# Norm passes and final products in two steps each, sums two steps later, table 1 by GpSimd, MLP tiles reordered

## The edit

In the layers, the two passes of the layer norm, until now both in one step, stand in two (`L2`, then `L3` a step later), and the transposes follow one step later than before. The sums of squares come four steps after `q` instead of two (in the second layer's first window still two). The two final products, of `k` and of `q`, stand in two steps. In the first layer the rotation's table of window 1 is loaded by GpSimd as soon as the last product of full attention is done, instead of by the sync engine after the stores of the first norm. At a layer's end three MLP tiles instead of two stand ahead of the last layer norms, and the tile (3, 0) comes as the last one between them instead of later.

```diff
--- before.py
+++ after.py
@@ -248,7 +248,9 @@
             if t < 2 or (kind, l, t - 2, 0) in self.ended:
                 self.lns.pop(0)
                 s.ex.append(("L2", stage, t))
-                self.push(kind, l, t, 0, now + (2 if t >= 12 and kind == "h" else 6 if kind == "X" and t < 7 else 5 if kind == "X" else 3))
+                if kind == "h":
+                    self.later[now + 1].append(("L3", stage, t))
+                self.push(kind, l, t, 0, now + (2 if t >= 12 and kind == "h" else 6 if kind == "X" and t < 7 else 5 if kind == "X" else 4))
         self.steps.append(s)
         for g in s.done:
             self.ended[self.jobs[g]] = now
@@ -280,7 +282,7 @@
         elif kind in "kq":
             self.later[now + 1].append(("SQ", l, job))
             if kind == "q":
-                self.norms.append((now + 2, l, a, b))
+                self.norms.append((now + (2 if l == 1 and a == 0 else 4), l, a, b))
 
     def closed(self, n, now):
 
@@ -371,7 +373,8 @@
             _, l, w, c = self.norms.pop(0)
             u = len(self.units)
             self.units.append((None, (l, w, c), False, False))
-            self.later[self.now() + 1].append(("F", l, (w, c)))
+            self.later[self.now() + 1].append(("F", l, (w, c, 0)))
+            self.later[self.now() + 2].append(("F", l, (w, c, 1)))
             self.ended[("n", l, w, c)] = self.now()
             self.step(mm, nk=u)
 
@@ -416,22 +419,23 @@
                 self.push("o", l, t, h)
         while self.queue or self.open:
             self.step(8)
-        for cc, b in first[2:4]:
+        for cc, b in first[2:5]:
             self.step(mlp=(l, cc, b))
         for what in ("L1", "LA"):
             for t in range(12, 16):
                 self.later[self.now() + (what == "LA")].append((what, l + 1, t))
         self.step(8)
-        for k, (cc, b) in enumerate(first[4:]):
+        for k, (cc, b) in enumerate(first[5:] + [(3, 0)]):
             if k < 4:
                 self.later[self.now()].append(("L2", l + 1, 12 + k))
+                self.later[self.now()].append(("L3", l + 1, 12 + k))
             self.step(mlp=(l, cc, b))
             if k > 0:
                 self.push("h", l, 11 + k, 0)
                 self.step(8)
         while self.later or self.lns or self.queue:
             self.step(8)
-        rest = [(cc, 3) for cc in range(3)] + [(cc, b) for cc in range(3, NHC) for b in range(4)]
+        rest = [(cc, 3) for cc in range(3)] + [(3, b) for b in range(1, 4)] + [(cc, b) for cc in range(4, NHC) for b in range(4)]
         for cc, b in rest:
             self.step(mlp=(l, cc, b))
         for t in range(NT):
@@ -646,12 +650,12 @@
         m.X2R = [at(35 + 4 * i, D, F32) for i in range(4)]
 
         s.add("D_id", "D_c", "D_cs", "D_bv", "D_cs1", "D_on", "D_tri", "D_x0", "D_x1", "D_x2", "D_x3", "D_x4", "D_x5", "D_x6", "D_x7", "D_qk0", "D_qk1", "D_wv0", "D_wv1", "D_wo", "D_bo",
-              "D_z", "D_lw", "D_lo", "D_lc", "D_sc", "D_tab0", "D_tab1", "D_tab2", "D_xr0", "D_xr1", "D_xr2", "D_xr3",
+              "D_z", "D_lw", "D_lo", "D_lc", "D_sc", "D_tabq", "D_tab0", "D_tab1", "D_tab2", "D_xr0", "D_xr1", "D_xr2", "D_xr3",
               "D_st0", "D_st1", "D_st2", "D_st3", "D_sh0", "D_sh1", "D_sh2", "D_sh3", "D_b2", "D_w10", "D_w11", "D_w12", "D_w13",
               "D_w2", "D_mx0", "D_mx1", "D_mx2", "D_ms0", "D_ms1", "D_ms2", "D_y0", "D_y1", "D_y2", "D_y3",
               "T_tr", "T_pj", "T_qk", "T_av", "T_a", "T_g", "T_w2",
               "S_xt", "S_exp", "S_pj", "S_sq", "S_ri", "S_rc", "S_rs", "S_gg", "S_own", "S_gel", "S_xb",
-              "V_cst", "V_xc", "V_pj", "V_ra", "V_rb", "V_ta", "V_kq", "V_oe", "V_rs", "V_rc", "V_ot", "V_own", "V_g", "V_mv", "V_ln",
+              "V_cst", "V_xc", "V_pj", "V_ra", "V_rb", "V_ta", "V_kq", "V_oe", "V_rs", "V_rc", "V_ot", "V_own", "V_g", "V_mv", "V_ln", "V_lt",
               "V_x0", "V_lb", "V_h2", "V_w2",
               "P_hz", "P_one", "P_kq", "P_sq", "P_ot", "P_xr", "P_xb", "P_tab", "P_ab", "P_own", "P_lone")
         D_x = [s.D_x0, s.D_x1, s.D_x2, s.D_x3, s.D_x4, s.D_x5, s.D_x6, s.D_x7]
@@ -702,7 +706,10 @@
 
         def tab_ready(e, l, w):
 
-            e.wait_ge(D_tab[w], 16 * ((2 * l + 1 + (w == 3)) if w % 2 else l + 1))
+            if l == 0 and w == 1:
+                e.wait_ge(s.D_tabq, 16)
+            else:
+                e.wait_ge(D_tab[w], 16 * ((2 * l + (w == 3)) if w % 2 else l + 1))
 
         def sums_used(e, n):
 
@@ -771,7 +778,7 @@
                 e.wait_ge(s.P_xr, 16)
             else:
                 after_w2(e, 0)
-            for w in (1, 2):
+            for w in range(2 - l, 3):
                 e.dma_start(out=m.TAB[w], in_=dins["xpos"][w]).then_inc(D_tab[w], 16)
             if l == 0:
 
@@ -915,6 +922,7 @@
                             e.dma_start(out=m.LO, in_=dins[f"l{l}_wo"]).then_inc(s.D_lo, 16)
                     elif kind == "W" and b == 1 and a == 15:
                         job_done(e, "W", 0, 15, 1)
+                        e.dma_start(out=m.TAB[1], in_=dins["xpos"][1]).then_inc(s.D_tabq, 16)
                         for w in (1, 2):
                             gpsimd_ones(e, w)
                     if kind == "q" and a == NW - 1 and b == LP - 1:
@@ -1331,6 +1339,8 @@
                         vector_mean(e, a, b, own)
                     elif what == "L2":
                         vector_norm(e, a, b, own)
+                    elif what == "L3":
+                        vector_scale(e, a, b)
                 if st.mlp is not None:
                     l, cc, b = st.mlp
                     i = mtile[l]
@@ -1404,8 +1414,12 @@
             l = stage - 1
             e.wait_ge(s.D_lc, 48 * (l + 1))
             e.wait_ge(s.V_ln, k)
-            e.scalar_tensor_tensor(m.LNT, m.XR[t % 4], mv[t % 4][:, 0:1], m.LG, ALU.subtract, ALU.mult).then_inc(s.V_own, own.up())
-            e.wait_ge(s.V_own, own.n)
+            e.scalar_tensor_tensor(m.LNT, m.XR[t % 4], mv[t % 4][:, 0:1], m.LG, ALU.subtract, ALU.mult).then_inc(s.V_lt, 1)
+
+        def vector_scale(e, stage, t):
+
+            l = stage - 1
+            e.wait_ge(s.V_lt, 16 * l + t + 1)
             if t >= 2:
                 job_done(e, "h", l, t - 2, 0)
             e.scalar_tensor_tensor(m.HB[t % 2], m.LNT, rstd[t % 4], m.LB, ALU.mult, ALU.add).then_inc(s.V_ln, 1)
@@ -1483,13 +1497,13 @@
                     e.wait_ge(s.V_pj, evicted[g][1])
                     e.bn_stats(stats[a % 4][:, 0:6], z).then_inc(s.V_own, own.up())
 
-        def vector_final(e, l, w, c):
+        def vector_final(e, l, w, c, i):
 
             e.wait_ge(s.S_ri, sums_of.index(sum_unit[(l, w, c)]) + 1)
-            for i, dst in enumerate((m.kT[w % 3][c], m.qT[w % 2][c])):
-                r = lrope(l, w, 2 * c + i)
-                e.wait_ge(s.P_ab, r + 1)
-                e.scalar_tensor_tensor(dst, m.RI[:, 512 * i:512 * i + 512], 1e12, m.TR[r % 4], ALU.min, ALU.mult).then_inc(s.V_kq, 1)
+            dst = (m.qT[w % 2][c] if i else m.kT[w % 3][c])
+            r = lrope(l, w, 2 * c + i)
+            e.wait_ge(s.P_ab, r + 1)
+            e.scalar_tensor_tensor(dst, m.RI[:, 512 * i:512 * i + 512], 1e12, m.TR[r % 4], ALU.min, ALU.mult).then_inc(s.V_kq, 1)
 
         def scalar_program(e):
             own = Count()
```

## The program it belongs to

```python
x = layernorm(x + attn(x))          # 16 heads, full attention over 2048 positions
x0 = x
for l in range(2):                  # ffn: two layers
    h = shift_token(x)              # second half of the features, one position later
    q, k, v = split(h @ wqkv[l], 3) # 8 heads of 64
    q = l2norm(q) * qs[l]; k = l2norm(k) * ks[l]
    q, k = rotary_xpos(q, k)
    o = local_attention(q, k, v)    # windows of 512, each with the one before it
    x = x + o @ wo[l]
    h = shift_token(x)
    h = (h - mean(h)) / sqrt(var(h) + 1e-5) * lg[l] + lb[l]
    a, g = split(h @ w1[l] + b1[l], 2)
    x = x + (a * gelu(g)) @ w2[l] + b2[l]
x = layernorm(x0 + x)
```

## The kernel as it stood

| | |
|---|---|
| time, median of 3 runs | 2444.74 us |
| lowest and highest run | 2296.75, 2567.76 us |
| profiled execution: its time | 2300.41 us |
| profiled execution: span of the slowest core | 2298.9 us |
| spans of all cores | 2281.3 to 2298.9 us |
| TensorE (PE) busy | 2064.6 us, 90% |
| VectorE (DVE) busy | 1134.9 us, 49% |
| ScalarE (ACT) busy | 1124.9 us, 49% |
| GpSimd (POOL) busy | 679.1 us, 30% |

### Its profile

How to read it: one execution, slowest core, us unless ns; L and a number is a source line. 1 busy time by engine, 2 the same in 40 slices (tenths; PEclk the granted TensorE clock), 3 DMA queues, 4 the chain that set the end, 5 groups by cost and what they waited for, 6 DMA issues and landing times.

```text
span 2298.9 us, 33402 instructions; the slowest of 8 cores (2281.3 to 2298.9 us)
## 1 busy us (share of the span) xinstructions
PE 2064.6 (90%) x10119; PEld 849.7 (37%) x10320; DVE 1134.9 (49%) x1759; ACT 1124.9 (49%) x1340; POOL 679.1 (30%) x558
## 2 busy tenths in 40 slices
PE   5999999989889778888899999997788889999998
PEld 2323222222223333333444444443333344444443
DVE  5565566555747756776322221115677742222354
ACT  2488889888777247675312211215667532212100
POOL 3243244433434564420110002226442011000453
PEclk9999999999999889999999999999998999999999
DMA  8200010300103240234562214423024356221343
GB/s 226 38 10 1 10 29 19 65 10 1 50 25 111 95 153 28 87 109 145 117 112 37 37 19 109 139 86 117 28 84 111 133 127 116 37 37 19 126 159 128
DMA packets 51929, 177.68 MB, mean 77 GB/s; under 512 B 6704, under 2 KB 7088, under 8 KB 49584
## 3 DMA queue, kind: packets, MB, share of 16 engines
q1 hardware_dynamic: 36640, 124.15, 15.4%
q0 software_dynamic: 15120, 51.39, 13.1%
HBM read 184.95 MB, written 41.95 MB: 99 GB/s over the span
## 4 chain that ended last, share of the span: by engine, by line
PE 71%; DVE 10%; issue 7%; ACT 5%; DMA 3%; POOL 2%; SPq 1%; DVEq 0%; ACTq 0%; POOLq 0%
PE PS L1242 24%; PE PS L1257 13%; PE PS L1119 8%; PE PS L1056 6%; PE PS L1162 5%; PE PS L1154 2%; PE PS L1175 2%; PE PS L1203 2%; PE PS L1199 2%; PE PS L1209 1%; PE PS L1131 1%; DMA spill_x<-ARENA 1%; ACT ARENA L1522 1%; DMA ARENA<-x 1%; DVE ARENA L1431 1%
## 5 line engine op out<-in xcount | busy, mean ns | idle before, releaser
L1522 ACT ACTIVATE ARENA<-PS,gbias 128x1024 bf16<-128x1024 f32 x512 | 552.1, 1114 | 98.8 <-PE PS L1057 97.5
L1242 PE MATMUL PS<-ARENA 128*128 128x512 bf16 x2634 | 586.4, 382 | 6.1 <-DVE ARENA L1350 3.1
L1242 PEld LDWEIGHTS PS<-ARENA 128*128 128x128 bf16 x2688 | 264.6, 99 | 324.0 <-issue 13.7
L1595 ACT ACTIVATE ARENA<-PS,b_s 128x512 f32<-128x512 f32 x168 | 115.2, 687 | 465.0 <-PE PS L1242 464.9
L1350 DVE SCALAR_TENSOR_TENSOR ARENA<-PS,b_s,ARENA 128x512 bf16<-128x512 f32 x168 | 126.1, 750 | 429.6 <-ACT ARENA L1595 429.4
L1119 PE MATMUL PS<-ARENA 128*128 128x512 bf16 x1002 | 302.9, 387 | 13.1 <-ACT ARENA L1522 8.1
L1257 PE MATMUL PS<-ARENA 128*128 128x512 bf16 x1379 | 306.1, 382 | 5.9 <-DVE ARENA L1344 4.4
L1056 PE MATMUL PS<-ARENA 64*128 64x512 bf16 x512 | 200.5, 392 | 13.7 <-ACT ARENA L1522 11.3
L1057 PE MATMUL PS<-ARENA 64*128 64x512 bf16 x512 | 201.2, 393 | 0.0
L1257 PEld LDWEIGHTS PS<-ARENA 128*128 128x128 bf16 x1408 | 137.8, 98 | 170.2 <-issue 9.7
L950 POOL DMA_DIRECT2D ARENA<-l_w x36 | 19.0, 528 | 579.2 <-PE PS L1242 578.3
(11 more groups left out here) (125 smaller groups left out, 2579.7 us busy)
## 6 DMA issues: line engine op xcount, KB each, us to landing
ARENA<-spill_x SPq DMA_DIRECT2D x80, 512.0 KB, 4.1
spill_x<-ARENA SPq DMA_DIRECT2D x64, 512.0 KB, 2.6
ARENA<-l_w POOLq DMA_DIRECT2D x44, 512.0 KB, 5.2
ARENA<-x SPq DMA_DIRECT2D x32, 512.0 KB, 6.7
ARENA<-l_w POOLq DMA_DIRECT2D x44, 256.0 KB, 8.1
ARENA<-xpos SPq DMA_DIRECT2D x8, 1024.0 KB, 7.4
ARENA<-spill_x SPq DMA_DIRECT2D x32, 256.0 KB, 2.8
out<-ARENA SPq DMA_DIRECT2D x16, 512.0 KB, 2.8
```

The lines of the kernel that those rows point to most:

```text
L1242: k = e.matmul(bank(2 * p + ag), m.W1[cc % 4][:, c * 256 + ag * 128:c * 256 + ag * 128 + 128], m.XW[b][:, c, :], start=c == 0, stop=c == 7)
L1522: e.activation(exps(u), bank(2 * (u % 2), 2), AF.Exp, bias=gbias[a % 2][:, b:b + 1], scale=GSCALE).then_inc(s.S_exp, 1)
L1595: e.activation(m.GL[i % 3], bank(2 * mlp_pair(i)[0] + 1), AF.Gelu, bias=b1c[:, NHC + cc:NHC + cc + 1]).then_inc(s.S_gel, 1)
```

## On the chip

The kernel now needs 0.67% more time.

| | before | changed |
|---|---|---|
| median, 10 runs each | 2297.7 us | 2313.31 us |
| lowest and highest | 2293.5, 2567.76 us | 2307.5, 2510.25 us |
| ratio, with its 95% interval | 1 | 1.0067 (1.0052 to 1.0082) |
| profiled execution: time, span of the slowest core | 2300.41, 2298.9 us | 2307.99, 2306.5 us |

The kernel became slower by 0.67%, some 15 us; 2268 us had been predicted, in a range up to 2300.

What follows compares the result with a forecast made beforehand. The prediction held that only the two window-attention stages, some 600 us together, could give time back; 14 + 7 + 9 + 4 - 5 = 29 us off 2297 us gave 2268 us, range 2240 to 2300.

Steps and rivals of the forecast that it cites:

- The distance of the transposes: In the steady windows, the transposes' distance to the norm's second pass stays unchanged, both moving one step; only the tail gains.
- The tail with one more MLP tile: At the layers' ends, one more MLP tile ahead (3.5 us) shortens transposes' waits on the norm's second pass: 7 us, both layers.
- The norm sums: In the windows, sums wait about 20 us for ScalarE's squares; two more steps of distance should remove 14 us.
- strongest way to the other side: VectorE delivers the last product 1.5 us late in each of 32 chunks, saved waits reappear at the scores: 2320 us.
- The shuffle: TensorE's waits for VectorE's shuffle, 21 and 17 us, lose a quarter with one pass before an eviction, not two: 9 us.
- The table: A single 5.1 us wait on the shuffle fits window 1's table coming late; an earlier load takes perhaps 4 us off.
- The one step less between the query's product and its scores: In 32 chunks the query's final product stands one step nearer to its scores: 5 us subtracted from the gain.

## Looking back

### Why the prediction was wrong

It forecast 29 us less, 2268 us; the kernel became 0.67% slower. The main cause is that the MLP of each layer starts nearly 10 us later behind the windows' last attention scores: 15.9 and 15.6 us instead of 6.0. TensorE stands at the transposes of tile 11 (the last of the third window), with ready MLP matmuls behind them. Taking that wait away (the MLP started early, all else as changed) brought the changed kernel from 1.0067 to 0.9957 of the time before; putting it alone into the kernel before made that 1.0075.

- **The distance of the transposes.** The prediction said that in the steady windows the transposes' distance to the norm's second pass is unchanged, since both move by one step, and that the tail behind them gains. This is the step that failed. The distance was the same, but the planner's loop that ends the windows goes by what is in its queue of products and transposes: one step later, tile 11's transposes were in it, and were put ahead of the MLP tiles that had covered the chain behind them. One wait of 9.0 and one of 8.3 us took the place of short ones of 1.3. With the norm's two passes in one step again and the transposes three steps behind, all else as changed, the kernel took 0.9937 of the time before.
- **The tail with one more MLP tile, 7 us for both layers.** The tile was to take 3.5 us off the wait of tile 12's transposes on the second pass in each layer. As medians over the cores that wait fell from 4.6 and 5.0 us to 3.7 and 3.2, 2.6 us in all, and with the MLP started early to 2.0 and 2.0. From the MLP's start to its second product the changed kernel gained 3.1 us in each layer. So the tail did gain, by less of this wait than forecast. No run priced the tile alone.
- **The norm sums, 14 us.** This term failed as well: the sums' waits on ScalarE's squares went as forecast, from 9.2 us to none in the first layer and from 10.6 to 3.0 in the second, and the time did not. With the MLP early, putting the sums back at two steps brought their waits back (15.1 and 13.3 us), and the kernel took 0.9931 of the time before instead of 0.9957, 6 us less. What the later sums gained at the head of the first layer was lost in its windows; there the `k`, `q`, `v` and `o` products and the scores waited instead. The prediction added up waits as if each were time; that saved waits might reappear further on was its strongest way to the other side (2320 us), but in the sum it had only 5 us.
- **The shuffle, 9 us.** The prediction took a quarter off TensorE's waits on VectorE's shuffle, as one pass instead of two would stand ahead of an eviction. In the first layer the transposes' waits on it fell from 6.9 to 2.6 us, but those of `k` and `q` rose from 6.7 to 9.2 and those of `o` from 3.2 to 7.9. In all they went from 21.4 to 23.0 us there, and from 16.7 to 18.0 in the second layer. With the norm in one step again and the MLP early the kernel took 0.9937 of the time before, no more than with the split (0.9957).
- **The table, 4 us.** The reading was right. In the kernel before GpSimd waited 4.9 us for a table (until 836.02 of the span), VectorE's multiplication ahead of the shuffle then 6.1 us for GpSimd (until 841.95), and the transposes 5.1 us for the shuffle (until 843.68). After the change nobody waits for a table, and the transposes' longest wait on the shuffle is 1.2 us. As the part was not run alone, its worth in time stays open.
- **The one step less between the query's product and its scores, 5 us of loss.** The trace shows no such loss: scores that waited for that product cost TensorE 0.9 us in the second layer and do not appear in the first. The scores waited for ScalarE's exponentials instead, 4.6 us before and 6.8 after in the first layer. So the 2320 us of the other side, which rested on this product coming late, lies near the measured time by chance.

The kernel with the MLP started early is 0.4% faster than the one before. So the other parts together were worth 10 us; that was not 29 even without the fault.

### What to carry to other kernels

In a kernel with a fixed plan, a distance changed by one step must be followed to the seams, where one stage's loop ends and the next begins: the condition there can put a long chain ahead of work that used to cover it. Waits of an engine that is fed in order are not a sum that can be collected; a wait removed counts only when the next one behind it does not grow; here 15.1 and 13.3 us of waits could be put back without any loss of time. It costs little to compare the time between the same two instructions in both traces, stage by stage, before any wait is explained; here that showed at once that 19.5 us had been added to one stretch of 6 us, in two layers.

### What the runs showed of the hardware

TensorE's granted clock in the changed kernel around the long wait, then around the MLP's start in the kernel before (length, then the busy time of TensorE, its weight loads, VectorE, ScalarE and GpSimd, each with its instructions, then granted clock, DMA share, GB/s):

```profile
1061.00:1070.00 9.00, 0.12 (x2) 0.00 (x0) 6.03 (x7) 3.28 (x6) 0.00 (x0) 0.50 0.18 57
1070.00:1073.00 3.00, 2.90 (x13) 1.60 (x14) 0.00 (x0) 1.01 (x1) 0.00 (x0) 0.50 0.02 5
1073.00:1076.00 3.00, 3.00 (x15) 1.41 (x14) 0.00 (x0) 0.29 (x1) 0.00 (x0) 0.98 0.00 0
```

```profile
1066.00:1069.00 3.00, 3.00 (x12) 1.21 (x10) 1.14 (x3) 2.41 (x4) 0.00 (x0) 0.54 0.60 180
1069.00:1072.00 3.00, 3.00 (x16) 1.34 (x15) 2.37 (x3) 1.72 (x4) 0.00 (x0) 1.00 0.00 0
```

After 9 us with hardly a matmul, the stretch from 1070 to 1073, in which the MLP starts, ran at 0.50 of the clock, the 1.2 GHz level. But the kernel before started its MLP at 0.54 too, after waits of only 1.85 and 1.34 us in a stretch in which TensorE had little work (5.12 us busy of the 10 from 1056 to 1066). The first 32 MLP matmuls took 8.17 us in the one and 8.37 us in the other, so the clock adds nothing to the difference at this place; the idle time itself does. With the MLP started early, its first 3.2 us ran at 0.83, and the same 32 matmuls took 7.55 us, 0.6 less than after the long wait:

```profile
1059.80:1063.00 3.20, 3.20 (x16) 1.47 (x15) 2.09 (x3) 1.69 (x4) 0.00 (x0) 0.83 0.52 169
```
